# The causal mask of the key scores as selections on GpSimd instead of matmuls in a two-layer vision transformer

## The chip, the cores and the metric

One core of a Trainium2 chip runs the whole program in one launch. The metric is the device time of that launch in microseconds.

## The reference

64 images of 14 x 14 patches become 197 tokens (196 and a class token) of width 192. Then come a causal attention with 12 heads of width 16 and rotated queries and keys, a layer of four experts with one chosen per token, a second causal attention without rotation, and a feed-forward layer. What matters here is in both attentions:

```
scores = einsum('bhqd,bhkd->bhqk', q, k) / sqrt(16)
scores = where(key > query, -inf, scores)     # triu(k=1)
attn   = softmax(scores, axis=-1)
out    = einsum('bhqk,bhkd->bhqd', attn, v)
```

## The kernel before, in words

`attention_phase` runs twice, as a0 (with the patch embedding and the rotation) and as a1 (its input is gathered from the experts' rows by indirect DMAs on GpSimd). Between them are the routing and the experts, behind them the feed-forward layer. The images go in 32 pairs. A pair has 394 tokens, a little over three tiles of 128, which are embedded (a0 only), normalized, transposed and split into parts apart from the pairs.

The stages of a pair are PR (projections), M, O and Y; `pair(s, stage)` gives the pair that is in a stage in step `s`, so a step works on four pairs at once. Each engine has the order of a step written out by hand at the end of its block; there are 36 steps and the engines meet only in semaphores. On TensorE a step is 16 calls of `both(u)`, and between them the projections, embeddings, transposes and products of the other stages.

Scores are computed twice. `row_scores` (banks `ps_b`) puts queries on the partitions, and VectorE takes their maximum per query (`maximum`, L642). GpSimd splits the negated maximum into three bf16 parts (`maxima`, L403 to L411), which TensorE transposes and which a DMA puts as three more rows under the queries. `key_scores` (banks `ps_c`) puts keys on the partitions; with the three rows the maximum is already taken off, and ScalarE writes the exponentials (`exponentials`, L452) straight to SBUF as fp32: keys 0 to 127 of all queries to `probs0[g]` (128 x 12 x 197) and keys 128 to 196 of queries 128 to 196 to `probs1[g]` (69 x 12 x 69), where g is the image of the pair. `weigh_values` (L824, L825) multiplies them with the values.

An image has eight banks, k = 0 to 7 for g = 0 and 8 to 15 for g = 1: six with two heads each of `probs0`, and two with six heads each of `probs1`. Both kinds of scores go through the helper `scores`: one matmul a head (L725) and, at the end, one matmul with the identity that adds -1e9 above the diagonal (L730, from `mask_q` or `mask_k`); that last matmul raises `sk_ps`, for which ScalarE waits. The mask covers 128 columns a head in a bank of two heads (256 in all) and 69 a head in a bank of six (414 in all). In `key_scores` the queries after 127 need no mask against the keys up to 127.

GpSimd's order of a step is: `maxima(o, 1)`, `rotated(i, 0)` and `rotated(i, 1)` (L387, L388, a0 only), `deviation` of each tile (L376 and L379, the reciprocal root of the variance), `third_part(i, 0)` and `third_part(i, 1)` (L394), `maxima(m, 0)`, and the gathers of a1. VectorE's order has `statistics` (L584 to L588), `normalize` (L596 and the copy L598), `rotate` (L618 in a0, L624 in a1), `without_first` (L630, "rest"), `second_part_of_tile` (L605, L607), `divide` (L653, L656) and `residual` (L664) between the maxima. `first_part` and `second_part` are ScalarE's (L462, L476).

On TensorE `project_qk` is L770, `embedding` L746, `transpose_tile` L758, `project_v` L781, `transpose_maxima` L801 and L802, `transpose_outputs` L835, `transpose_normalized` L844 and `project_output` L856. Several of them share the bank `ps_front`, which is free when its last reader is done.

Of the kernel before, what the change touches and what calls it, by code (L numbers as in the profile page):

```python
# [20 lines left out]
P = 128  # L21
# [96 lines left out]
def attention_phase(nc, name, x_dram, h_in, h_out, scratch, w, tables, embed, experts=None):  # L118

    with ExitStack() as ctx:  # L120
        def sb(n, shape, dt=F32):
            return ctx.enter_context(nc.sbuf_tensor(f"{name}_{n}", shape, dt))

        def sem(n):
            return nc.alloc_semaphore(name=f"{name}_{n}")
# [9 lines left out]
        ident = sb("ident", [P, P])  # L135
        ident_b = sb("ident_b", [P, P], BF16)
        mask_q = sb("mask_q", [P, P], BF16)
        mask_k = sb("mask_k", [P, P], BF16)
        wqk = sb("wqk", [P, 4, 2 * D])
        wv = sb("wv", [P, 4, D])  # L140
        w_in = sb("w_in", [P, 2, 3 * D])
# [56 lines left out]
        v_ps, v_done = sem("v_ps"), sem("v_done")  # L198
        sq_ps, max_done, nm_step, nm_done = sem("sq_ps"), sem("max_done"), sem("nm_step"), sem("nm_done")
        mt_ps, mt_done, mrows_in = sem("mt_ps"), sem("mt_done"), sems("mrows_in", 2)  # L200
        sk_ps, exp_done, av_ps, o_done, ot_ps = sem("sk_ps"), sem("exp_done"), sem("av_ps"), sem("o_done"), sem("ot_ps")
        inv_done, on_done, ont_ps, ont_done = sem("inv_done"), sem("on_done"), sem("ont_ps"), sem("ont_done")
        y_ps, hres_in, y_done, y_out = sem("y_ps"), sems("hres_in", 2), sem("y_done"), sems("y_out", 2)

        NS = 8
        NK = 2 * NS
        LATER = 2
        CONSTS = 14
        LN_STEPS = 3
        NM_STEPS = 4  # L210
        HI, MID, LO = range(3)
        Q_SLOTS = (HI, HI, HI, MID, MID, LO)
        K_SLOTS = (HI, MID, LO, HI, MID, HI)
# [132 lines left out]

        @block.gpsimd
        def _(pool):
            setup = [lambda: nc.gpsimd.memset(mask_q[:], 0.0), lambda: nc.gpsimd.memset(mask_k[:], 0.0),
                     lambda: nc.gpsimd.memset(mx[:], 0.0), lambda: nc.gpsimd.memset(neg_half[:], -0.5)]  # L350
            setup += [lambda t=t: nc.gpsimd.memset(t[:], 0.0) for t in h_res]
            setup += [lambda t=t: nc.gpsimd.memset(t[:], 1.0) for t in V]
            setup += [lambda t=t: nc.gpsimd.memset(t[SK:P], 1.0) for t in KT]
            setup += [lambda: nc.gpsimd.affine_select(out=mask_q[:], in_=mask_q[:], compare_op=ALU.is_ge, fill=NEG, base=0,
                                                      pattern=[[-1, P]], channel_multiplier=1),
                      lambda: nc.gpsimd.affine_select(out=mask_k[:], in_=mask_k[:], compare_op=ALU.is_ge, fill=NEG, base=0,
                                                      pattern=[[1, P]], channel_multiplier=-1)]
            for n, fill in enumerate(setup):
                at_least(pool, consts, n)
                fill().then_inc(consts, 1)  # L360
            pool.wait_ge(consts, len(setup))
            assert len(setup) == CONSTS

            def gather(n):
                if embed or n is None:
                    return
                u = n % TILE_BUFS
                at_least(pool, h_ready, n - TILE_BUFS + 1)
                nc.gpsimd.indirect_dma_start(out=gathered[u][0:rows(n)], out_offset=None, in_=y_rows,
                                             in_offset=bass.IndirectOffsetOnAxis(ap=index_all[0:rows(n), n:n + 1], axis=0))\  # L370
                    .then_inc(rows_in[u], 16)

            def deviation(n):
                if n is not None:
                    pool.wait_ge(ln_step, LN_STEPS * n + 2)
                    nc.gpsimd.tensor_scalar_add(veps[:], mv[:, 1:2], EPS).then_inc(veps_done, 1)  # L376
                    pool.wait_ge(veps_done, n + 1)
                    at_least(pool, xn_done, n)
                    nc.gpsimd.tensor_tensor(rstd[:], veps[:], neg_half[:], ALU.pow).then_inc(rstd_done, 1)  # L379

            def rotated(i, j):
                if i is None or not rope:
                    return
                pool.wait_ge(rope_done, 4 * i + 2 * j + 2)
                at_least(pool, rest_done, 2 * (i - 1) + j + 1)
                even, odd = 2 * j, 2 * j + 1
                nc.gpsimd.tensor_tensor(qk[:, even], rq[:, even, 0], rq[:, odd, 1], ALU.subtract).then_inc(qk_done, 1)  # L387
                nc.gpsimd.tensor_tensor(qk[:, odd], rq[:, odd, 0], rq[:, even, 1], ALU.add).then_inc(qk_done, 1)  # L388

            def third_part(i, j):  # L390
                if i is not None:
                    pool.wait_ge(mid_done, 2 * i + j + 1)
                    at_least(pool, written[j][LO], 16 * i)
                    nc.gpsimd.tensor_tensor(parts[:, 2 * j:2 * j + 2, LO], rest[:, 2 * j:2 * j + 2],  # L394
                                            parts[:, 2 * j:2 * j + 2, MID], ALU.subtract).then_inc(lo_done, 1)

            def maxima(i, g):
                if i is None:
                    return
                n = image(i, g)  # L400
                pool.wait_ge(max_done, NK * i + NS * (g + 1))
                at_least(pool, mt_ps, n - 1)
                nc.gpsimd.tensor_scalar_mul(nm[:], mx[:, g], -1.0).then_inc(nm_step, 1)  # L403
                pool.wait_ge(nm_step, NM_STEPS * n + 1)
                nc.gpsimd.tensor_copy(nm_parts[:, g, :, 0], nm[:]).then_inc(nm_step, 1)
                pool.wait_ge(nm_step, NM_STEPS * n + 2)
                nc.gpsimd.tensor_tensor(nm_rest[:], nm[:], nm_parts[:, g, :, 0], ALU.subtract).then_inc(nm_step, 1)
                pool.wait_ge(nm_step, NM_STEPS * n + 3)
                nc.gpsimd.tensor_copy(nm_parts[:, g, :, 1], nm_rest[:]).then_inc(nm_step, 1)
                pool.wait_ge(nm_step, NM_STEPS * n + 4)  # L410
                nc.gpsimd.tensor_tensor(nm_parts[:, g, :, 2], nm_rest[:], nm_parts[:, g, :, 1], ALU.subtract)\  # L411
                    .then_inc(nm_done, 1)

            for n in range(2):
                gather(n)
            for s in range(STEPS):
                i, m, o, v = (pair(s, stage) for stage in (PR, M, O, Y))

                def gather_ahead(n):
                    if tile_at(s, n) is not None and tile_at(s, n) + 2 < TILES:  # L420
                        gather(tile_at(s, n) + 2)
                maxima(o, 1)
                gather_ahead(0)
                rotated(i, 0)
                deviation(tile_at(s, 0))
                gather_ahead(1)
                rotated(i, 1)
                third_part(i, 0)
                deviation(tile_at(s, 1))
                third_part(i, 1)  # L430
                maxima(m, 0)
                gather_ahead(2)
                deviation(tile_at(s, 2))
                gather_ahead(3)
                deviation(tile_at(s, 3))

        @block.scalar
        def _(act):
# [272 lines left out]
        def _(pe):  # L711
# [6 lines left out]
            def scores(bank, k, left, right, depth, first, mask, big):  # L718

                heads, small = score_banks(k)  # L720
                at = k // NS * TOK
                (l0, l1), (r0, r1), m0 = first if small else big
                width = r1 - r0
                for n, hd in enumerate(heads):
                    mm(bank[0:l1 - l0, n * width:(n + 1) * width], left[0:depth, hd, at + l0:at + l1], right[0:depth, hd, at + r0:at + r1],  # L725
                       start=(n == 0), stop=False, skip_group_check=True)
                span = width - m0 if m0 else min(width, l1 - l0)
                out = bank[0:l1 - l0, 0:len(heads) * width].rearrange("p (h q) -> p h q", h=len(heads))[:, :, m0:m0 + span]
                rhs = mask[0:l1 - l0, None, 0:span].broadcast_to([l1 - l0, len(heads), span])
                return mm(out, ident_b[0:l1 - l0, 0:l1 - l0], rhs, start=False, stop=True, skip_group_check=True)  # L730
# [73 lines left out]
            def key_scores(i, k):  # L804
                if i is None:
                    return
                p = i % RING
                if k % NS == 0:
                    pe.wait_ge(mrows_in[k // NS], 16 * (i + 1))
                at_least(pe, exp_done, NK * i + k - 1)  # L810
                scores(ps_c[k % 2], k, KT[p], QT[p], SK + MROWS, ((P, TOK), (P, TOK), 0), mask_k, ((0, P), (0, TOK), 0)).then_inc(sk_ps, 1)

            def weigh_values(i, g):
                if i is None:
                    return
                n = image(i, g)
                pe.wait_ge(exp_done, NK * i + NS * (g + 1))
                pe.wait_ge(v_done, n + 1)
                at_least(pe, ont_done, n)
                values = V[i % RING]  # L820
# [958 lines left out]
```

## Time and profile before

| | |
|---|---|
| median of 3 runs | 3394.2 us (3388.61 to 3395.06) |
| the profiled run | 3394.47 us, span 3392.6 us |
| mean granted clock of TensorE | 0.929 |
| first attention a0 | from the start to about 1210 us |
| second attention a1 | from about 1890 to about 2960 us |
| TensorE matmul busy | 2938.4 us |
| VectorE busy | 1925.0 us |
| ScalarE busy | 1325.6 us |
| GpSimd busy | 936.7 us |

PE is TensorE, DVE VectorE, ACT ScalarE, POOL GpSimd. In a row of a timeline, the first number is the start in us, the second the duration, and a bracket holds the idle time of the engine before the instruction and who ended it. The names after the line are output<-inputs; matmuls are pipelined, so the distance between two starts tells more than a duration.

### The profile page before, as it was taken

Reading aid. Unit: us, or ns where it says so; the run is one execution under the profiler, and the core shown is the slowest. Engines: PE = TensorE matmul, PEld = TensorE weight load, DVE = VectorE, ACT = ScalarE, POOL = GpSimd, SP = SyncE. Lnnn points to the kernel's source line nnn. Section 1 sums busy time; section 2 is a strip of 40 time slices with the busy share of each in tenths; the row PEclk is TensorE's granted clock in tenths of the full one; section 3 lists DMA queues with packets and bytes.
Section 4 is the critical chain, followed back from the end, with each engine's and each line's share of the span. In section 5 each row is a group of like instructions: output and inputs, shape, how many; then the busy total and the mean of one; then the engine's idle time right before and its main releaser. Section 6 shows DMA issues by size and latency. Waiting matters only on the chain. (4 is left out here: it accounts for less than half of the span.)

```text
span 3392.6 us, 73793 instructions
## 1 busy us (share of the span) xinstructions
PE 2938.4 (87%) x27030; PEld 2593.1 (76%) x27030; DVE 1925.0 (57%) x4983; ACT 1325.6 (39%) x2996; POOL 936.7 (28%) x1645
## 2 busy tenths in 40 slices
PE   4889989899899968499999388888888888779999
PEld 3777778787777767499999367777777677679999
DVE  3667667676676657533333266666666666344443
ACT  1344434444344411133333144444445444423333
POOL 4333233233332237400000433333333333100010
PEclk8899999999999965599999679999999999989999
DMA  4666656656666443212121266675666676311111
GB/s 124 137 156 143 151 140 149 156 139 150 148 145 149 96 161 110 89 51 59 57 58 56 64 132 140 143 142 125 143 145 135 131 148 134 87 39 49 49 52 38
DMA packets 323505, 383.31 MB, mean 113 GB/s; under 512 B 57346, under 2 KB 293282, under 8 KB 310914
## 3 DMA queue, kind: packets, MB, share of 16 engines
q1 hardware_dynamic: 308738, 358.08, 45.5%
q0 software_dynamic: 9472, 19.38, 2.2%
q8 instruction: 189, 3.10, 0.4%
q10 hardware_dynamic: 4992, 1.82, 0.3%
q14 instruction: 114, 0.93, 0.1%
HBM read 247.55 MB, written 129.76 MB: 111 GB/s over the span
## 5 line engine op out<-in xcount | busy, mean ns | idle before, releaser
L642 DVE TENSOR_REDUCE a_mx<-a_ps_b 128x2 f32<-128x394 f32 (+1 forms) x1024 | 569.9, 562 | 315.3 <-PE a_ps_b L730 305.5
L452 ACT ACTIVATE a_probs<-a_ps_c 128x394 f32<-128x394 f32 (+1 forms) x1024 | 511.7, 505 | 425.5 <-PE a_ps_c L730 421.9
L770 PE MATMUL a_ps_work<-a_xs,a_wqk 128*96 128x394 f32 x1280 | 308.0, 373 | 119.5 <-DVE a_xs L607 45.2
L725 PE MATMUL a_ps_b<-a_KT,a_QT 96*128 96x197 bf16 (+1 forms) x3072 | 362.6, 228 | 17.8 <-DVE a_mx L642 9.5
L725 PE MATMUL a_ps_c<-a_QT,a_KT 99*128 99x197 bf16 (+1 forms) x3072 | 365.3, 229 | 2.9 <-DMA a_QT<-a_mT 1.5
L770 PEld LDWEIGHTS a_ps_work<-a_xs,a_wqk 128*96 128x96 f32 x1280 | 198.7, 171 | 195.7 <-DVE a_rest L624 71.4
L730 PE MATMUL a_ps_b<-a_mask_q,a_ident_b 128*128 128x256 bf16 (+1 forms) x1024 | 306.1, 299 | 0.0
L730 PE MATMUL a_ps_c<-a_mask_k,a_ident_b 128*128 128x256 bf16 (+1 forms) x1024 | 304.9, 298 | 0.0
L725 PEld LDWEIGHTS a_ps_b<-a_KT,a_QT 96*128 96x128 bf16 (+1 forms) x3072 | 248.2, 110 | 58.5 <-DVE a_mx L642 18.5
L725 PEld LDWEIGHTS a_ps_c<-a_QT,a_KT 99*128 99x128 bf16 (+1 forms) x3072 | 215.6, 109 | 85.0 <-issue 48.9
L394 POOL TENSOR_TENSOR a_parts<-a_rest,a_parts 96x788 bf16<-96x788 f32 x128 | 201.5, 1574 | 222.0 <-ACT a_parts L476 221.7
L746 PE MATMUL a_ps_front<-a_w_tok,a_patches 128*128 128x192 f32 x1188 | 217.4, 334 | 28.6 <-DVE a_wv L571 24.7
L1585 ACT ACTIVATE e_hid<-e_ps_up,e_b 128x384 f32<-128x384 f32 x222 | 129.1, 582 | 273.8 <-PE e_ps_up L1640 230.4
L403 POOL TENSOR_SCALAR a_nm<-a_mx 128x24 f32<-128x24 f32 x128 | 38.7, 302 | 698.6 <-DVE a_mx L642 698.6
L1657 PE MATMUL e_ps_y<-e_w,e_hid 128*128 128x192 f32 x1332 | 226.4, 329 | 1.3 <-ACT e_hid L1585 0.7
L1657 PEld LDWEIGHTS e_ps_y<-e_w,e_hid 128*128 128x128 f32 x1332 | 215.4, 190 | 10.1 <-ACT e_hid L1585 10.1
L746 PEld LDWEIGHTS a_ps_front<-a_w_tok,a_patches 128*128 128x128 f32 x1188 | 198.0, 196 | 30.4 <-issue 30.3
L1044 ACT ACTIVATE f_hid<-f_ps_up,f_b 128x384 f32<-128x384 f32 x198 | 115.3, 582 | 248.1 <-PE f_ps_up L1151 248.1
L1640 PE MATMUL e_ps_up<-e_xT,e_w 128*128 128x384 f32 x1110 | 205.6, 343 | 6.7 <-DVE e_xT L1616 6.7
L1170 PE MATMUL f_ps_y<-f_w,f_hid 128*128 128x192 f32 x1188 | 201.9, 329 | 1.2 <-ACT f_hid L1044 0.7
L1640 PEld LDWEIGHTS e_ps_up<-e_xT,e_w 128*128 128x128 f32 x1110 | 194.6, 190 | 7.1 <-DVE e_xT L1616 7.1
L1170 PEld LDWEIGHTS f_ps_y<-f_w,f_hid 128*128 128x128 f32 x1188 | 192.1, 190 | 9.2 <-ACT f_hid L1044 9.2
(182 smaller groups left out, 5569.3 us busy)
## 6 DMA issues: line engine op xcount, KB each, us to landing
scratch<-a_parts SPq DMA_DIRECT2D x384, 147.8 KB, 4.7
a_QT<-scratch SPq DMA_DIRECT2D x384, 147.8 KB, 4.7
a_KT<-scratch SPq DMA_DIRECT2D x384, 147.8 KB, 4.1
a_patches<-in_patches SPq DMA_DIRECT2D x99, 480.0 KB, 5.0
h_attn<-a_y SPq DMA_DIRECT2D x128, 96.0 KB
e_x<-sorted_x SPq DMA_DIRECT2D x37, 288.0 KB, 2.8
sorted_y<-e_y SPq DMA_DIRECT2D x37, 288.0 KB, 2.2
f_h<-h_attn SPq DMA_DIRECT2D x33, 288.0 KB, 3.0
```

What stands on the lines that cost most here:

```text
L394: nc.gpsimd.tensor_tensor(parts[:, 2 * j:2 * j + 2, LO], rest[:, 2 * j:2 * j + 2], parts[:, 2 * j:2 * j + 2, MID], ALU.subtract).then_inc( ...
L452: nc.scalar.activation(dst[:, heads[0]:heads[0] + n], ps_c[k % 2][0:size, 0:n * width].rearrange("p (h q) -> p h q", h=n), ACT.Exp, scale= ...
L642: nc.vector.tensor_reduce(mx[0:size, g, t, heads[0]:heads[0] + n], ps_b[k % 2][0:size, 0:n * width].rearrange("p (h q) -> p h q", h=n), AX ...
L725: mm(bank[0:l1 - l0, n * width:(n + 1) * width], left[0:depth, hd, at + l0:at + l1], right[0:depth, hd, at + r0:at + r1], start=(n == 0), ...
L730: return mm(out, ident_b[0:l1 - l0, 0:l1 - l0], rhs, start=False, stop=True, skip_group_check=True)
L746: last = mm(ps_front[:, 0:D], patches[u][:, c * P:(c + 1) * P], w_tok[:, c], start=(c == 0), stop=(c == PC - 1))
L770: last = mm(ps_work[0:KC, 0:G], wqk[:, ws, c * KC:(c + 1) * KC].bitcast(F32R), xs[:, x, at:at + G].bitcast(F32R), start=(n == 0), stop=(n ...
L1044: nc.scalar.activation(hid[p % 2][:, m], ps_up[m % UP_BANKS][:, 0:TS], ACT.Gelu_apprx_tanh, bias=b1[:, m:m + 1]).then_inc(gelu_done, 1)
L1170: last = mm(ps_y[:, k // 2, (k % 2) * D:(k % 2 + 1) * D], hid[p % 2][:, m, k * P:(k + 1) * P], w2[:, m], start=(m == 0), stop=(m == HC - 1))
L1585: nc.scalar.activation(hid[p][:, m], ps_up[m % UP_BANKS][:, 0:TS], ACT.Gelu, bias=b1[p][:, m:m + 1])\
L1640: last = mm(ps_up[m % UP_BANKS][:, 0:TS], w1[p][:, ws, m * P:(m + 1) * P].bitcast(F32R), xT[p][:, xs].bitcast(F32R), start=(n == 0), stop= ...
L1657: last = mm(ps_y[:, k // 2, (k % 2) * D:(k % 2 + 1) * D], hid[p][:, m, k * P:(k + 1) * P], w2[p][:, m], start=(m == 0), stop=(m == HC - 1))
```

## The change

The matmul with `mask_k` is gone, and so are the mask and its two setup instructions. Where `scores` gets no mask, its last score matmul ends the group and raises the semaphore. The row scores keep their mask.

GpSimd sets the exponentials above the diagonal to zero in place, in three `affine_select` an image, six a pair: `causal_weights(i, g, n)` with n = 0 for heads 0 to 5 of `probs0`, n = 1 for heads 6 to 11 (both 128 x 6 x 128) and n = 2 for `probs1` (69 x 12 x 69). Each waits for the exponentials of its banks. `weigh_values` waits for the new semaphore `causal` (three an image) in place of the exponentials.

```diff
+            def causal_weights(i, g, n):
+                if i is not None:
+                    exps, probs = ((3, probs0[g][:, 0:6, 0:P]), (6, probs0[g][:, 6:HEADS, 0:P]), (NS, probs1[g][:]))[n]
+                    pool.wait_ge(exp_done, NK * i + NS * g + exps)
+                    nc.gpsimd.affine_select(out=probs, in_=probs, compare_op=ALU.is_ge, fill=0.0, base=0,
+                                            pattern=[[0, probs.shape[1]], [1, probs.shape[2]]], channel_multiplier=-1)\
+                        .then_inc(causal, 1)
...
+                causal_weights(v, 1, 2)
                 maxima(o, 1)
                 gather_ahead(0)
                 rotated(i, 0)
                 deviation(tile_at(s, 0))
+                causal_weights(o, 0, 0)
                 gather_ahead(1)
                 rotated(i, 1)
+                causal_weights(o, 0, 1)
                 third_part(i, 0)
                 deviation(tile_at(s, 1))
+                causal_weights(o, 0, 2)
                 third_part(i, 1)
                 maxima(m, 0)
                 gather_ahead(2)
                 deviation(tile_at(s, 2))
+                causal_weights(o, 1, 0)
                 gather_ahead(3)
                 deviation(tile_at(s, 3))
+                causal_weights(o, 1, 1)
...
+                    last = mm(bank[0:l1 - l0, n * width:(n + 1) * width], left[0:depth, hd, at + l0:at + l1],
+                              right[0:depth, hd, at + r0:at + r1], start=(n == 0), stop=(mask is None), skip_group_check=True)
+                if mask is None:
+                    return last
...
-                scores(ps_c[k % 2], k, KT[p], QT[p], SK + MROWS, ((P, TOK), (P, TOK), 0), mask_k, ((0, P), (0, TOK), 0)).then_inc(sk_ps, 1)
+                scores(ps_c[k % 2], k, KT[p], QT[p], SK + MROWS, ((P, TOK), (P, TOK), 0), None, ((0, P), (0, TOK), 0)).then_inc(sk_ps, 1)
...
-                pe.wait_ge(exp_done, NK * i + NS * (g + 1))
+                pe.wait_ge(causal, SELECTS * (n + 1))
```

## Rows read from the trace of the kernel before

**Rows 1.** Page, part 1: busy time and share of the span, by engine
```profile
PE 2938.4 (87%) x27030; PEld 2593.1 (76%) x27030; DVE 1925.0 (57%) x4983; ACT 1325.6 (39%) x2996; POOL 936.7 (28%) x1645
```

**Rows 2.** Windows: length; busy us of PE, PEld, DVE, ACT, POOL; clock; DMA
```profile
200.00:1200.00 1000.00, 909.81 (x9936) 784.96 (x9928) 669.73 (x1476) 439.62 (x1033) 311.27 (x614) 0.99 0.62 142
...
2200.00:2900.00 700.00, 618.08 (x6992) 506.86 (x6994) 448.36 (x1150) 343.45 (x857) 251.19 (x477) 0.96 0.66 137
```

**Rows 3.** Waits of TensorE in 200:1200 us, first phase (total, times, longest)
```profile
PE a_ps_front L801 <- DVE a_h L584: 24.7, 27, 0.9
...
PE a_ps_work L770 <- DVE a_rq L618: 22.7, 52, 0.5
...
PE a_ps_work L770 <- DVE a_xs L607: 21.5, 27, 0.8
...
PE a_ps_front L781 <- DVE a_y L664: 11.8, 28, 0.8
```

**Rows 4.** Waits of TensorE in 2200:2900 us, second phase
```profile
PE a_ps_work L770 <- DVE a_rest L624: 28.0, 43, 0.7
...
PE a_ps_o L844 <- DVE a_ON L656: 24.3, 22, 1.2
```

**Rows 5.** Timeline, start and duration: a key mask, the next, a rotation
```profile
716.09 0.28 PE L730 MATMUL a_ps_c<-a_mask_k,a_ident_b 128*128 128x256 bf16 x1
...
716.21 0.34 PE L725 MATMUL a_ps_b<-a_KT,a_QT 96*128 96x197 bf16 x2
...
717.58 0.97 DVE L618 TENSOR_TENSOR a_rq<-a_ps_work,a_turn 96x788 f32<-96x788 f32 x1
```

**Rows 6.** Timeline: from the second embedding to the first value projection
```profile
722.73 2.12 PE L746 MATMUL a_ps_front<-a_w_tok,a_patches 128*128 128x192 f32 x12
...
724.88 0.36 DVE L584 TENSOR_TENSOR a_h<-a_ps_front,a_patches 128x192 f32<-128x192 f32 x1 [0.93 <-PE a_ps_front L746]
...
726.28 0.56 POOL L379 TENSOR_TENSOR a_rstd<-a_veps,a_neg_half 128x1 f32<-128x1 f32 x1
...
727.09 0.97 DVE L630 TENSOR_TENSOR a_rest<-a_qk,a_parts 96x788 f32<-96x788 f32 x1
...
729.21 0.56 DVE L664 TENSOR_TENSOR a_y<-a_ps_front,a_h_res 128x384 f32<-128x384 f32 x1
...
729.82 1.25 PE L781 MATMUL a_ps_front<-a_wv,a_xs 128*128 128x192 f32 x10
```

**Rows 7.** Timeline: from the third deviation to the transposed outputs
```profile
737.91 0.57 POOL L379 TENSOR_TENSOR a_rstd<-a_veps,a_neg_half 128x1 f32<-128x1 f32 x1
...
738.51 0.38 DVE L596 TENSOR_SCALAR a_xn<-a_h,a_mv,a_rstd 128x192 f32<-128x192 f32 x1 [0.54 <-POOL a_rstd L379]
...
738.92 0.20 DVE L598 COPY a_xn<-a_xn 128x64 f32<-128x64 f32 x1
...
740.52 0.55 PE L844 MATMUL a_ps_o<-a_ident,a_ON 128*96 128x128 f32 x4
```

**Rows 8.** Timeline, second phase: the transposes wait for VectorE
```profile
2506.48 0.55 PE L844 MATMUL a_ps_o<-a_ident,a_ON 128*96 128x128 f32 x4 [1.10 <-DVE a_ON L656]
```

**Rows 9.** Timeline: GpSimd and VectorE instructions that meet, warm-up and steady state
```profile
62.13 1.71 DVE L630 TENSOR_TENSOR a_rest<-a_qk,a_parts 96x788 f32<-96x788 f32 x1 [0.79 <-ACT a_parts L462]
...
62.97 0.94 POOL L376 TENSOR_SCALAR a_veps<-a_mv 128x1 f32<-128x1 f32 x1
...
720.85 0.94 POOL L387 TENSOR_TENSOR a_qk<-a_rq 96x394 f32<-96x394 f32 x1 [2.80 <-DVE a_rq L618]
...
721.09 0.76 DVE L598 COPY a_xn<-a_xn 128x64 f32<-128x64 f32 x1
```

**Rows 10.** Lines of GpSimd by form: count, busy, mean ns of one
```profile
L352 POOL MEMSET a_V<- 128x1536 f32 x6 | 8.3, 1379 | 0.3
...
L351 POOL MEMSET a_h_res<- 128x384 f32 x4 | 1.7, 418 | 0.2
...
L356 POOL TENSOR_SCALAR_AFFINE_SELECT a_mask_k<-a_mask_k 128x128 bf16<-128x128 bf16 x2 | 0.6, 292 | 0.3
```

More of the change, by code:

```diff
@@ L137, in attention_phase @@
         mask_q = sb("mask_q", [P, P], BF16)
-        mask_k = sb("mask_k", [P, P], BF16)
         wqk = sb("wqk", [P, 4, 2 * D])
@@ L200, in attention_phase @@
         mt_ps, mt_done, mrows_in = sem("mt_ps"), sem("mt_done"), sems("mrows_in", 2)
-        sk_ps, exp_done, av_ps, o_done, ot_ps = sem("sk_ps"), sem("exp_done"), sem("av_ps"), sem("o_done"), sem("ot_ps")
+        sk_ps, exp_done, causal, av_ps, o_done, ot_ps = sem("sk_ps"), sem("exp_done"), sem("causal"), sem("av_ps"), sem("o_done"), sem("ot_ps")
         inv_done, on_done, ont_ps, ont_done = sem("inv_done"), sem("on_done"), sem("ont_ps"), sem("ont_done")
@@ L207, in attention_phase @@
         LATER = 2
-        CONSTS = 14
+        CONSTS = 12
         LN_STEPS = 3
         NM_STEPS = 4
+        SELECTS = 3
         HI, MID, LO = range(3)
@@ L348, in _ @@
         def _(pool):
-            setup = [lambda: nc.gpsimd.memset(mask_q[:], 0.0), lambda: nc.gpsimd.memset(mask_k[:], 0.0),
+            setup = [lambda: nc.gpsimd.memset(mask_q[:], 0.0),
                      lambda: nc.gpsimd.memset(mx[:], 0.0), lambda: nc.gpsimd.memset(neg_half[:], -0.5)]
@@ L354, in _ @@
             setup += [lambda: nc.gpsimd.affine_select(out=mask_q[:], in_=mask_q[:], compare_op=ALU.is_ge, fill=NEG, base=0,
-                                                      pattern=[[-1, P]], channel_multiplier=1),
-                      lambda: nc.gpsimd.affine_select(out=mask_k[:], in_=mask_k[:], compare_op=ALU.is_ge, fill=NEG, base=0,
-                                                      pattern=[[1, P]], channel_multiplier=-1)]
+                                                      pattern=[[-1, P]], channel_multiplier=1)]
             for n, fill in enumerate(setup):
@@ L724, in scores @@
                 for n, hd in enumerate(heads):
-                    mm(bank[0:l1 - l0, n * width:(n + 1) * width], left[0:depth, hd, at + l0:at + l1], right[0:depth, hd, at + r0:at + r1],
-                       start=(n == 0), stop=False, skip_group_check=True)
+                    last = mm(bank[0:l1 - l0, n * width:(n + 1) * width], left[0:depth, hd, at + l0:at + l1],
+                              right[0:depth, hd, at + r0:at + r1], start=(n == 0), stop=(mask is None), skip_group_check=True)
+                if mask is None:
+                    return last
                 span = width - m0 if m0 else min(width, l1 - l0)
```

## The prediction

> **What bounds the kernel now.** I read the busy shares first, then windows of the steady stretches, then the waits of TensorE, then the timeline of one pair. TensorE is busy 87% of the span, GpSimd 28% [rows 1]: it looks as if any matmul removed is time gained and GpSimd has room. The windows say the same at first: in the first attention phase TensorE is busy 910 of 1000 us at a granted clock of 0.99, in the second 618 of 700 [rows 2]. But its remaining idle time is not scattered. In the first phase it is almost all in four waits for VectorE, most of them once a pair (27 or 28 times; a pair takes some 34.5 us) [rows 3]; in the second two more stand out [rows 4]. So a pair is a relay: stretches in which TensorE sets the pace, and stretches in which a serial chain through ScalarE, VectorE and GpSimd does, with TensorE filling in score banks beside it. A matmul that is removed counts only in the first kind. I therefore went through one pair of each phase and asked for each of the 16 key masks which kind it lies in.
>
> **Removed: 16 mask matmuls a pair.** From the start of a key mask of 256 columns to the next matmul it is 0.12 us, read to 0.01 (0.11 to 0.12) [rows 5]; I take 0.115, and for the four 414-column ones 0.115 x 414/256 = 0.185. That is 12 x 0.115 + 4 x 0.185 = 2.12 us a pair, 64 pairs: 136 us if all of it counted.
>
> First phase, score bank by score bank:
> - Banks 0, 1 and 4 lie beside chains (last slice of the normalized tile to the first projection; projection, rotation, next projection) for which TensorE already waits [rows 3]. Nothing. Bank 3: the rotation after it starts at 717.58 with no idle time of VectorE before it [rows 5]; VectorE comes from the statistics and is as late as the projection. Nothing. Bank 2 lies ahead of the embedding matmuls that start that chain: 0.115.
> - Banks 5 and 6 lie ahead of the second embedding, which ends at 724.85. From there VectorE runs without a gap: h, statistics, maximum, division, rest, second part, maximum, residual, to 729.77, and the value projection starts at 729.82 [rows 6]. Banks 5 and 6 count (0.115 + 0.185 = 0.30), 7 to 10 lie beside the chain: nothing.
> - Bank 11 is ahead of the transpose of the second tile: 0.115. From that transpose a chain leads through h, GpSimd's reciprocal root (to 738.48), the normalization, its copy, a maximum and the division to the transposes at 740.52, which start as the division ends [rows 7], and through the residual to the second value projection, for which TensorE waits now [rows 3]. Banks 12, 13, 14: nothing.
> - Bank 15 is ahead of the last maximum, behind which the last slices wait: 0.185.
>
> Sum 0.715 us a pair, 22.9 us for 32 pairs. In the second phase there is no embedding; the four projections are one chain (TensorE, ScalarE, VectorE; rest is waited for [rows 4]), so banks 1 to 4 give nothing, and of 5 to 10 only 5. That leaves 5, 11 and 15: 0.115 + 0.115 + 0.185 = 0.415, 13.3 us for 32 pairs. Together 36 us of the 136.
>
> The memset and the selection that built the key mask go too, at both starts: under 1 us, beside the weight loads. Taken as 0.
>
> **Added: six selections a pair, in place, on fp32.** Four are 128 x 768, two are 69 x 828. The trace has only one of 128 elements, 0.292 us; GpSimd's memsets grow by (1379 - 418)/(1536 - 384) = 0.834 ns an element [rows 10]. Bounds: 0.29 us if nothing grew, 0.292 x 6 = 1.75 us if all did. I take one pass at the memset's slope, because both write each element once: 0.292 + 640 x 0.834 ns = 0.82 us (0.88 for 828). Busy time: 4 x 0.82 + 2 x 0.88 = 5 us a pair, beside 311 us in 1000 us, some 11 us a pair, now [rows 2]: there is room.
>
> The Trainium skill ("GPSIMD Engine Reference", section Performance versus the Vector engine) gives 1.03 cycles of 1.2 GHz an element for a light loop body and 1.8 for the best ordinary loop; that would be an estimated 0.84 or 1.25 us for 768 elements. No row here decides between the two.
>
> Queued behind each selection and its new wait for ScalarE are the rotations, third parts, maxima and deviations of GpSimd. The selections lie in its gaps: 2.80 us idle before the rotated rows [rows 9]. Those for exponentials 0 to 2 and 3 to 5 end before the rotation and the third part are due; the one for 6 and 7 pushes the third part by under 1 us, whose reader is a DMA of the next pair. The values are weighed behind the value projection, at 729.82 + 1.25 [rows 6], some 2 us after the selection for 6 and 7 ends: the new wait of TensorE for it costs 0, and if GpSimd ran later than that it would cost the difference.
>
> **The cost: the path that GpSimd shares with VectorE.** Two instructions that met show it. In the warm-up a two-input rest took 1.71 us instead of 0.97 (the 0.97 in [rows 6]), and the one-element GpSimd instruction issued meanwhile took 0.94. In steady state the copy of 0.20 us [rows 7] took 0.76 beside a GpSimd subtraction and ended 0.06 us after it [rows 9]. One waits for the other to end, and short one-input GpSimd work is included. PSUM reads of VectorE don't do this. Now the selection for exponentials 8 to 10 stands right behind the third tile's reciprocal root, the instruction that releases the normalization and its copy [rows 7]. It starts some 0.1 us after the normalization, as the subtraction did, and the copy waits for it: 0.56 us was lost to an instruction of 0.88, so 0.50 to one of 0.82. Bounds: 0 and, at 1.75, 1.43 us. This is on the chain to the transposes in both phases: they start as it ends in the one [rows 7], and wait 1.10 us for it in the other [rows 8]. 64 x 0.50 = 32 us. The Trainium skill ("GPSIMD Engine Reference", section Specifications) names this contention for VectorE's two-port and two-input instructions; by that rule alone, the normalization and copy are affected and the PSUM readers aren't, as the rows show.
>
> **Sum.** 36 - 32 = 4 us less. The profiled run took 3394.47 us with a span of 3392.6, and the median is 3394.2; the difference is nothing here. Forecast 3390 us.
>
> **Rivals.**
> 1. No collision, or a short selection: if it is nearer 0.55 us than 0.82, the copy loses 0.23 (15 us): 3394 - 36 + 15 = 3373; if the path isn't held at all, 3394 - 36 = 3358. For: only instructions with bigger GpSimd tiles are seen holding off a copy. Against: the 0.94 us of a one-element instruction [rows 9].
> 2. Slower by a second collision: the selection for exponentials 6 and 7 gets the path ahead of the second rest (727.09 [rows 6]). GpSimd's second reciprocal root ends at 726.84 [rows 6] and stays there relative to the projections, since a third part comes before it; the rest starts 0.25 us later now, and moves some 0.30 us forward (banks 5 and 6). So the rest should be first by about 0.05 us. If it isn't, the residual and the value projection come 0.8 us later in each pair of the first phase: +26, so 3390 + 26 = 3416. It decides at 0.1 us.
> 3. Slower by a slow selection: at 1.25 us the copy loses 0.93, 64 x 0.43 = +27 us: 3417; at 1.75 it would be 3390 + 60 = 3450.
> 4. The matmuls count in full: 3394 - 136 = 3258. Against it stand the waits of [rows 3] and [rows 4].
>
> **How the numbers follow.** Forecast case 0.45, from 3380 to 3400 by itself; rival 1 0.22; rival 2 0.15; rival 3 0.15; rival 4 0.03. What a measurement of this kernel tells from no change is 0.2%, 6.8 us. Of the forecast case, 0.16 lies below that and 0.04 above. Faster: 0.22 + 0.03 + 0.16 = 0.41. Slower: 0.15 + 0.15 + 0.04 = 0.34. Same: 0.25. The range leaves out rival 4 and the far part of rival 3: 3356 to 3424.
>
> **What would show it.** Right: selections of 0.8 to 0.9 us; the copy of the third tile at 0.6 to 0.8 us instead of 0.20 in both phases; TensorE's waits for the division at about 0.8 us a pair in the first phase where it has none now, and up from 1.10 in the second; its busy time some 130 us lower or more with nearly the same span. Wrong: second rests of 1.7 us (rival 2), selections over 1.1 us (rival 3), copies at 0.20 (rival 1), or waits for VectorE that don't grow (rival 4).

## The result and the profile after

| | before | after |
|---|---|---|
| median | 3394.63 us | 3499.26 us |
| profiled run, span | 3392.6 us | 3496.3 us |
| mean granted clock | 0.929 | 0.891 |
| GpSimd busy | 936.7 us | 1321.7 us |
| first phase, first to last residual | 163.1 to 1207.9: 1044.8 us | 165.0 to 1237.4: 1072.4 us |
| second phase, first to last residual | 2030.2 to 2956.1: 925.9 us | 2068.6 to 3060.6: 992.0 us |

The ratio is 1.0314, with a 95% interval of 1.0296 to 1.0332: 3.1% slower, and outside of the range. Of the 103.7 us between the two spans, 27.6 lie in the first phase, 66.1 in the second, and most of the rest between the two (822.3 and 831.2 us), where the second phase's first steps run too. The code that was removed and added is nearly the same in both phases, so already this split needs a reason.

The page after, busy time by engine and the group of the selections:

```profile
PE 2935.1 (84%) x26006; PEld 2565.5 (73%) x26006; DVE 2019.2 (58%) x4983; ACT 1313.7 (38%) x2996; POOL 1321.7 (38%) x2025
...
L416 POOL TENSOR_SCALAR_AFFINE_SELECT a_probs<-a_probs 128x768 f32<-128x768 f32 (+1 forms) x384 | 392.4, 1029 | 331.3 <-ACT a_probs L464 331.1
```

A thousand matmuls fewer, and TensorE is as busy as before, in a longer span. Its stretches, with the columns of [rows 2]:

```profile
200.00:1200.00 1000.00, 872.97 (x9164) 739.36 (x9163) 689.18 (x1457) 419.99 (x1000) 499.85 (x773) 0.96 0.61 141
2200.00:2900.00 700.00, 579.69 (x6153) 469.82 (x6150) 464.34 (x1079) 314.35 (x795) 347.31 (x571) 0.88 0.63 129
```

The clock went from 0.99 to 0.96 in the first phase and from 0.96 to 0.88 in the second: the same matmuls take longer. The waits of TensorE over the whole run; the first row is the kernel before, the others are the changed one:

```profile
PE a_ps_o L844 <- DVE a_ON L656: 34.1, 30, 1.9
...
PE a_ps_o L858 <- DVE a_ON L668: 116.0, 58, 3.0
...
PE a_ps_work L784 <- DVE a_rest L636: 44.1, 74, 1.3
PE a_ps_work L784 <- DVE a_xs L619: 43.5, 61, 1.5
...
PE a_ps_o L838 <- POOL a_probs L416: 3.8, 2, 1.9
```

The waits for the slices and the rest are much as in the kernel before. What stands out is the wait for the division, L858 for `a_ON`: it was 34.1 us in all before and is 116.0 now, and its longest went from 1.9 to 3.0 us. It is the wait ahead of the transposes of the divided outputs, [rows 7, 8]. The same place in the timeline, first phase:

```profile
753.71 0.58 POOL L377 TENSOR_TENSOR a_rstd<-a_veps,a_neg_half 128x1 f32<-128x1 f32 x1
...
754.24 1.71 POOL L416 TENSOR_SCALAR_AFFINE_SELECT a_probs<-a_probs 128x768 f32<-128x768 f32 x2
754.32 0.91 DVE L608 TENSOR_SCALAR a_xn<-a_h,a_mv,a_rstd 128x192 f32<-128x192 f32 x1 [0.55 <-POOL a_rstd L377]
...
755.27 0.73 DVE L610 COPY a_xn<-a_xn 128x64 f32<-128x64 f32 x1
...
757.40 0.55 PE L858 MATMUL a_ps_o<-a_ident,a_ON 128*96 128x128 f32 x4 [1.32 <-DVE a_ON L668]
```

This answers [rows 7]. The reciprocal root ends at 754.29. The selection was already issued at 754.24, ahead of the normalization, and "x2" says that the next one, for exponentials 11 to 13, follows without a gap, to 755.95. The normalization takes 0.91 us instead of 0.38 and the copy 0.73 instead of 0.20: each waits for one selection, 0.53 us each. TensorE waits 1.32 us where it had waited for nothing. In the second phase:

```profile
2607.42 0.58 POOL L377 TENSOR_TENSOR a_rstd<-a_veps,a_neg_half 128x1 f32<-128x1 f32 x1
...
2607.96 1.70 POOL L416 TENSOR_SCALAR_AFFINE_SELECT a_probs<-a_probs 128x768 f32<-128x768 f32 x2
...
2608.03 0.92 DVE L608 TENSOR_SCALAR a_xn<-a_h,a_mv,a_rstd 128x192 f32<-128x192 f32 x1 [0.42 <-POOL a_rstd L377]
...
2608.98 0.73 DVE L610 COPY a_xn<-a_xn 128x64 f32<-128x64 f32 x1
...
2611.11 0.89 PE L858 MATMUL a_ps_o<-a_ident,a_ON 128*96 128x128 f32 x4 [2.70 <-DVE a_ON L668]
...
2612.08 2.16 PE L795 MATMUL a_ps_front<-a_wv,a_xs 128*128 128x192 f32 x10
```

Here the wait was 1.10 us [rows 8] and is 2.70 now. And the value projection behind it takes 2.16 us, which takes 1.25 in [rows 6]. The windows around this place show why; the number before the last two is the granted clock. The last two rows look closer at the wait itself:

```profile
2602.00:2606.00 4.00, 4.00 (x73) 3.45 (x71) 2.00 (x5) 2.48 (x8) 2.25 (x6) 1.00 0.68 121
2606.00:2610.00 4.00, 2.42 (x24) 2.02 (x21) 3.41 (x8) 1.01 (x2) 2.48 (x4) 1.00 0.87 176
2610.00:2614.00 4.00, 2.89 (x16) 2.85 (x17) 1.96 (x6) 0.86 (x3) 0.00 (x0) 0.52 0.91 133
2614.00:2618.00 4.00, 3.52 (x24) 2.83 (x23) 1.96 (x6) 1.39 (x3) 1.00 (x1) 0.50 0.67 208
2618.00:2622.00 4.00, 3.78 (x18) 2.41 (x18) 1.06 (x2) 0.99 (x3) 1.19 (x5) 0.50 0.04 14
2622.00:2626.00 4.00, 3.19 (x21) 2.49 (x18) 2.97 (x8) 2.15 (x5) 2.51 (x4) 0.78 0.35 87
...
2608.50:2610.00 1.50, 0.00 (x0) 0.00 (x0) 1.47 (x3) 0.18 (x1) 1.17 (x2) 1.00 0.66 149
2610.00:2611.00 1.00, 0.00 (x0) 0.00 (x0) 0.97 (x5) 0.00 (x0) 0.00 (x0) 0.56 0.93 170
```

The clock falls to 0.50, the lower level of 1.2 GHz, inside the wait: at about 2610.1, when TensorE had done nothing for 1.7 of the 2.70 us. It stays there for more than ten microseconds, in which TensorE is soon busy again for 3.5 us and more of 4. The Trainium skill ("TensorE: Matmul & The Clock Gate", section HAM oscillation — how this bites in real kernels) describes a kernel whose bursts of matmuls each start at half the clock, because TensorE waits for DMAs between them. The trace agrees that a wait between matmuls is followed by half the clock; the waits there are longer than the 2.70 us here. The same wait isn't followed by a long stretch at the lower clock in every pair, as the next table shows.

The distance from pair to pair makes it countable. I take the starts of the second image's residual; these are the regular pairs, without those with a fourth tile (42 and 37 us before) and the ends:

```
                first phase      second phase
before          34.9             30.1 and 31.3, about half each
after           35.0, some 36.8  31.0, 33.7 and 34.4
```

The wait ahead of the transposes is as regular: in nearly all pairs, none before and 1.3 us after in the first phase, 1.1 and 2.7 us in the second.

VectorE's and GpSimd's groups, by form. The first two rows are the normalization and the copy of the kernel before:

```profile
L596 DVE TENSOR_SCALAR a_xn<-a_h,a_mv,a_rstd 128x192 f32<-128x192 f32 x198 | 96.6, 488 | 42.1 <-POOL a_rstd L379 41.8
L598 DVE COPY a_xn<-a_xn 128x64 f32<-128x64 f32 x198 | 61.2, 309 | 6.8
...
L608 DVE TENSOR_SCALAR a_xn<-a_h,a_mv,a_rstd 128x192 f32<-128x192 f32 x198 | 155.1, 783 | 42.3 <-POOL a_rstd L377 42.0
...
L610 DVE COPY a_xn<-a_xn 128x64 f32<-128x64 f32 x198 | 92.1, 465 | 6.8
...
L642 DVE TENSOR_TENSOR a_rest<-a_qk,a_parts 96x788 f32<-96x788 f32 x64 | 72.4, 1131 | 1.0 <-ACT a_parts L474 1.0
```

```profile
L416 POOL TENSOR_SCALAR_AFFINE_SELECT a_probs<-a_probs 128x768 f32<-128x768 f32 x256 | 241.5, 953 | 46.6 <-ACT a_probs L464 46.5
...
L416 POOL TENSOR_SCALAR_AFFINE_SELECT a_probs<-a_probs 69x828 f32<-69x828 f32 x128 | 151.0, 1180 | 284.7 <-ACT a_probs L464 284.7
```

The holding off goes both ways. The first rest of a pair delays the selection for exponentials 3 to 5, and the second one the selection for 6 and 7, which starts in the same hundredth of a microsecond:

```profile
743.00 1.82 POOL L416 TENSOR_SCALAR_AFFINE_SELECT a_probs<-a_probs 69x828 f32<-69x828 f32 x1
...
743.00 0.97 DVE L642 TENSOR_TENSOR a_rest<-a_qk,a_parts 96x788 f32<-96x788 f32 x1
```

Here the rest keeps its 0.97 us and the selection takes 1.82 instead of 1.00.

### The profile page after: what moved, and what is told of

Its sections match the earlier page's. It is cut to its first block and busy times, and to the rows that moved or that the text cites. A ratio compares the mean times of both kernels' runs of the same rounds, so it can differ in the third digit from the quotient of the medians.

```text
span 3496.3 us, 72124 instructions
## 1 busy us (share of the span) xinstructions
PE 2935.1 (84%) x26006; PEld 2565.5 (73%) x26006; DVE 2019.2 (58%) x4983; ACT 1313.7 (38%) x2996; POOL 1321.7 (38%) x2025
## 3 DMA queue, kind: packets, MB, share of 16 engines
q10 hardware_dynamic: 4992, 1.82, 0.2%
## 5 line engine op out<-in xcount | busy, mean ns | idle before, releaser
L416 POOL TENSOR_SCALAR_AFFINE_SELECT a_probs<-a_probs 128x768 f32<-128x768 f32 (+1 forms) x384 | 392.4, 1029 | 331.3 <-ACT a_probs L464 331.1
L784 PE MATMUL a_ps_work<-a_xs,a_wqk 128*96 128x394 f32 x1280 | 356.6, 418 | 118.7 <-DVE a_rest L636 44.1
L737 PE MATMUL a_ps_b<-a_KT,a_QT 96*128 96x197 bf16 (+1 forms) x3072 | 384.3, 239 | 28.4 <-DVE a_mx L654 20.7
L737 PE MATMUL a_ps_c<-a_QT,a_KT 99*128 99x197 bf16 (+1 forms) x3072 | 385.9, 238 | 2.5 <-ACT a_probs L464 2.0
L784 PEld LDWEIGHTS a_ps_work<-a_xs,a_wqk 128*96 128x96 f32 x1280 | 231.4, 198 | 206.2 <-DVE a_rest L636 68.2
L744 PE MATMUL a_ps_b<-a_mask_q,a_ident_b 128*128 128x256 bf16 (+1 forms) x1024 | 325.0, 317 | 0.0
L737 PEld LDWEIGHTS a_ps_c<-a_QT,a_KT 99*128 99x128 bf16 (+1 forms) x3072 | 225.3, 114 | 96.6 <-issue 58.9
L737 PEld LDWEIGHTS a_ps_b<-a_KT,a_QT 96*128 96x128 bf16 (+1 forms) x3072 | 235.8, 118 | 48.7 <-DVE a_mx L654 32.6
L760 PEld LDWEIGHTS a_ps_front<-a_w_tok,a_patches 128*128 128x128 f32 x1188 | 201.9, 199 | 30.5 <-issue 30.4
L838 PE MATMUL a_ps_o<-a_probs,a_V 128*32 128x197 f32 x3072 | 197.6, 343 | 5.2 <-POOL a_probs L416 3.8
```

What stands on the lines that cost most here:

```text
L416: nc.gpsimd.affine_select(out=probs, in_=probs, compare_op=ALU.is_ge, fill=0.0, base=0, pattern=[[0, probs.shape[1]], [1, probs.shape[2]]] ...
L737: last = mm(bank[0:l1 - l0, n * width:(n + 1) * width], left[0:depth, hd, at + l0:at + l1], right[0:depth, hd, at + r0:at + r1], start=(n ...
L760: last = mm(ps_front[:, 0:D], patches[u][:, c * P:(c + 1) * P], w_tok[:, c], start=(c == 0), stop=(c == PC - 1))
L784: last = mm(ps_work[0:KC, 0:G], wqk[:, ws, c * KC:(c + 1) * KC].bitcast(F32R), xs[:, x, at:at + G].bitcast(F32R), start=(n == 0), stop=(n ...
L838: mm(out, values[:, g, 0, hd], probs0[g][:, hd], start=True, stop=True, tile_position=(0, q0))
```

## The experiments

In each, only what the diff shows differs from the changed kernel, unless the text names another. The pair distances are read as above, from each kernel's own trace.

### The two selections moved

```diff
-                deviation(tile_at(s, 2)); causal_weights(o, 1, 0)
+                causal_weights(o, 1, 0)       # ahead of gather_ahead(2), deviation(tile_at(s, 2))
-                deviation(tile_at(s, 3)); causal_weights(o, 1, 1)
-                causal_weights(v, 1, 2)
+                causal_weights(v, 1, 2); causal_weights(v, 1, 1)
```

> The changed kernel with its two selections behind the third tile's reciprocal root put elsewhere: the one for exponentials 8 to 10 ahead of the third deviation, the one for 11 to 13 to the start of the next step, behind the one for 14 and 15. Theory A (the two hold off the normalization and its copy by 0.54 + 0.53 us a pair, the longer stall of TensorE lowers its clock, and both together are what the change costs): the copies are back at 0.20 us, the clock of the second phase at 0.96 to 0.98, and the time is what the removed matmuls give by my banks, 3394 - 36 = 3358 us, between 3340 and 3375. Rival B (it is the mere GpSimd load or the new wait of TensorE for the selections, wherever they stand): it stays within 20 us of the changed kernel, 3480 to 3520.

Measured: 3390.7 us, ratio to the kernel before 0.9995 (0.9986 to 1.0005). No change from before, and 3.1% faster than the changed kernel with the same six selections. Its trace:

```profile
L608 DVE TENSOR_SCALAR a_xn<-a_h,a_mv,a_rstd 128x192 f32<-128x192 f32 x198 | 124.4, 628 | 42.7 <-POOL a_rstd L377 42.4
...
L610 DVE COPY a_xn<-a_xn 128x64 f32<-128x64 f32 x198 | 62.4, 315 | 6.8
```

The copy's mean is back at 0.315 us (0.309 before), the normalization's at 0.628 (0.488 before). The mean hides that the third tile's normalization is at 0.38 us again in both phases. What is left above 0.488 are the first and second tiles' of the second phase, 0.87 and 0.66 us, one beside a selection and one beside a third part that a selection has pushed back. Nothing waits for those: a pair with them and one without any selection both take 29.9 us (below). Theory A holds in its cause: it isn't the load of GpSimd, nor the wait of TensorE for the selections. The clock of the second phase came out at 0.95, a little under what I had expected. And 3391 isn't 3358: 33 us of the gain that I had counted are missing. The next kernels account for most of it: the removed matmuls are worth 18 us less than I had said, and here, where two selections stand in the next step, the last pair of each phase is 15.5 us behind the one before it instead of 8.9, 13 us in all.

### Only the second one moved

```diff
-                causal_weights(o, 1, 1)
-                causal_weights(v, 1, 2)
+                causal_weights(v, 1, 2); causal_weights(v, 1, 1)
```

> Only the selection for exponentials 11 to 13 is moved to the start of the next step; the one for 8 to 10 stays behind the third reciprocal root. Theory A: the normalization is still held off by 0.54 us, the copy is back at 0.20 us. Without a change of clock that gives 3358 + 64 x 0.54 = 3393 us; if the clock still falls in the second phase, up to 3440. Rival B: near the changed kernel, 3480 to 3520.

Measured: 3461.03 us (four runs from 3451.02 to 3478.53), 1.0206 (1.0166 to 1.0246).

```profile
L608 DVE TENSOR_SCALAR a_xn<-a_h,a_mv,a_rstd 128x192 f32<-128x192 f32 x198 | 155.5, 785 | 42.3 <-POOL a_rstd L377 42.0
...
L610 DVE COPY a_xn<-a_xn 128x64 f32<-128x64 f32 x198 | 62.5, 315 | 6.8
```

The copy is free and the normalization is still held off, as expected; the time lies 21 us above the upper end that I gave. The pairs say why: 34.4 us in the first phase, half a microsecond over the kernel above (33.9), which is the one hold-off. In the second most are 30.5 or 34.1, at a granted clock of 0.87 (2200 to 2900 us): more than half fall into the low clock, with a single hold-off. So the cost in time isn't in proportion to the hold-off.

### No selections

The selections and the waits for them are gone, so the key scores aren't masked at all.

```diff
-                causal_weights(...)             # all six
-                pe.wait_ge(causal, SELECTS * (n + 1))
+                pe.wait_ge(exp_done, NK * i + NS * (g + 1))
```

> The changed kernel without the six selections and their waits: no mask on the key scores at all, so the weights above the diagonal stay in the sums. It shows what the removed matmuls are worth. Theory A with my banks: 36 us, so 3358 us, clock as before. If the relay view is wrong and all counts: 3394 - 136 = 3258. Rival C (TensorE with less work loses its clock by that alone): a mean clock under 0.91 and 3394 us or more.

Measured: 3372.89 us, 0.9943 (0.9926 to 0.996). Removing 1024 matmuls that would add up to 136 us gives 17 or 18.

```profile
200.00:1200.00 1000.00, 871.38 (x9522) 741.68 (x9512) 673.57 (x1517) 435.27 (x1038) 316.85 (x623) 0.98 0.63 146
2200.00:2900.00 700.00, 582.60 (x6594) 475.84 (x6591) 446.43 (x1127) 335.95 (x848) 242.11 (x462) 0.94 0.66 135
```

First phase: pairs of 33.9 us instead of 34.9. Second phase: 29.9 in some and 30.8 to 31.2 in the others, on average no better than before, at a clock of 0.94 where before had 0.96. Rival C fails by its own numbers (the mean clock is 0.922, the time under 3394 us), but its mechanism is there in part: with less work to fill the wait, TensorE waits 1.6 us for the division in the pairs of the second phase instead of 1.1, and loses its clock in more of them than before.

### The key masks put back

```diff
-                scores(ps_c[k % 2], k, ..., None, ((0, P), (0, TOK), 0))
+                scores(ps_c[k % 2], k, ..., mask_k, ((0, P), (0, TOK), 0))
```

> The changed kernel with the key mask matmuls put back beside the selections, so only work is added to the kernel before. Theory A: the same two hold-offs, so TensorE waits for the division 0.3 us a pair less than in the changed kernel (its masks 13 and 14 fill it), the time is 3394 + 64 x 1.07 = 3462 us plus what the clock costs, at most 3530. Rival C (the removal lowers the clock): the clock stays as in the kernel before, 0.93, and the time at or under 3462.

Measured: 3503.86 us, 1.0324 (1.0302 to 1.0345). Under the selections, the removal of all the masks is worth some 5 us of 136, less than the intervals of the two ratios (1.0324 and 1.0314) tell apart.

```profile
L611 DVE TENSOR_SCALAR a_xn<-a_h,a_mv,a_rstd 128x192 f32<-128x192 f32 x198 | 155.4, 785 | 42.4 <-POOL a_rstd L380 42.1
...
L613 DVE COPY a_xn<-a_xn 128x64 f32<-128x64 f32 x198 | 92.3, 466 | 6.8
L645 DVE TENSOR_TENSOR a_rest<-a_qk,a_parts 96x788 f32<-96x788 f32 x64 | 88.5, 1384 | 1.0 <-ACT a_parts L477 1.0
```

The same two hold-offs. The first phase's clock stays at 0.99, and its pairs take 36.3 us: 34.9 + 1.07, and 0.3 more. Here the rest takes 1.384 us on average instead of 1.122 (before) or 1.131 (after):

```profile
749.86 0.99 POOL L419 TENSOR_SCALAR_AFFINE_SELECT a_probs<-a_probs 69x828 f32<-69x828 f32 x1
...
750.13 1.54 DVE L645 TENSOR_TENSOR a_rest<-a_qk,a_parts 96x788 f32<-96x788 f32 x1
```

That is the second collision of my rival 2, with the selection first and the second rest held off to 1.54 us; it happens where TensorE hasn't moved forward, and didn't happen in the changed kernel.

Rival C is refuted as the whole cause: the mean clock falls to 0.913 with all the masks in place, and the time is far over 3462 us. But the second phase's clock (2200 to 2900 us), 0.91, lies between the 0.96 before and the 0.88 of the changed kernel, so the removal lowers it further. That is part of why so little is left of the 136 us: from first to last residual, the changed kernel is 17.8 us shorter in the first phase (1072.4 instead of 1090.2) and 7.5 us longer in the second (992.0 instead of 984.5).

### TensorE kept busy in the stall, in the changed kernel

Two row score matmuls are repeated with the same operands and nothing else is changed. They are those of call 14, `both(14)`; since the row scores run two banks behind, this is row score bank 12, with two heads. Where the expectations here and below say row score bank 14, they mean this one.

```diff
-                for n, hd in enumerate(heads):
+                for n, hd in list(enumerate(heads)) * (1 + again):
...
-                    row_scores(...)
+                    row_scores(..., again=(4 if rope else 8) if u == 14 else 0)
```

> The changed kernel, with the two score matmuls of row score bank 14 repeated (4 more times in the first phase, 8 in the second: 0.7 and 1.4 us of useless TensorE work in the stall of 1.32 and 2.70 us ahead of the transposes of the divided outputs). Nothing else waits for less. Clock theory (the long stall lowers TensorE's clock to half for some 10 us, and that costs 1.8 us in some pairs of the first phase and about 3 us in most of the second): the pairs of 36.8 us become 35.0, those of 33.7 and 34.4 about 31.0, the granted clock of the second phase goes from 0.88 to 0.97, and the time falls by 50 to 75 us, to 3425 to 3450. Rival (the clock is only a sign; the hold-off of 1.07 us and TensorE's load make the time): the added work makes no difference or adds to it, 3495 or more.

Measured: 3445.07 us, 1.0168 (1.0151 to 1.0185). Useless work, 54 us faster.

```profile
200.00:1200.00 1000.00, 881.17 (x9647) 753.28 (x9639) 694.16 (x1470) 429.40 (x1027) 506.55 (x788) 0.99 0.61 142
2200.00:2900.00 700.00, 599.53 (x6660) 491.48 (x6658) 476.21 (x1108) 321.23 (x816) 355.37 (x584) 0.93 0.64 133
```

The clock rose from 0.96 to 0.99 and from 0.88 to 0.93 (I had expected 0.97). In the first phase only two pairs are left at 36.6, the others are 35.0; in the second half are at 31.0 and half still at 33.7, since 1.3 us of the stall remain. The hold-offs are unchanged (means of 0.783 and 0.465 us, as in the changed kernel). It is the clock, and it is worth at least these 54 us.

### The same with the selections moved, and in the kernel before

As above, with `again=(1 if rope else 5)` in the kernel with both selections moved, and `(0 if rope else 4)` in the kernel before.

> The kernel with both selections moved, and the same repetition in bank 14 (once in the first phase, 5 times in the second, 0.9 us in a stall of up to 1.9 us). Clock theory: its second phase, now at 0.95 with pairs of 29.9 to 31.2 us, has 29.9 us in every pair: 27 x 0.8 = 20 us less, 3370. Rival: 3390 or more.

> The kernel before with 4 repetitions in bank 14 of the second phase alone (0.7 us in a stall of 1.10 us). It shows what the same repair is worth without the change. Clock theory: the pairs of 31.3 us become 30.1, half of 27 pairs, 16 us less, 3376. Rival: no difference, 3390.

Measured: 3364.63 us, 0.9929 (0.9915 to 0.9943), and 3373.67 us, 0.9953 (0.9939 to 0.9968). Their windows of the second phase, in this order:

```profile
2200.00:2900.00 700.00, 597.64 (x7033) 490.15 (x7033) 471.32 (x1139) 342.38 (x871) 369.35 (x613) 0.98 0.65 135
```

```profile
2200.00:2900.00 700.00, 629.37 (x7326) 520.59 (x7325) 453.32 (x1159) 348.55 (x872) 248.48 (x474) 0.99 0.67 139
```

Both have nearly full clock. In the kernel before, all regular pairs of the second phase take 30.1 us; the 31.3 are gone. In the other all but three take 29.9 or 30.0. That shows what the key masks did in the second phase beside masking: with them a pair is 30.1 us, without 29.9, so they cost 0.2 us a pair. And since the kernel with neither masks nor selections had 0.94 where the kernel before has 0.96, their work helped to hold the clock.

### The selection waits for the copy

The order on GpSimd is that of the changed kernel.

```diff
+                    if behind is not None:
+                        pool.wait_ge(xn_done, behind + 1)
...
-                causal_weights(o, 1, 0)
+                causal_weights(o, 1, 0, tile_at(s, 2))
```

> The changed kernel, only that the selection for exponentials 8 to 10 waits until the third tile's copy is done, so that neither selection can hold off the normalization or the copy. The order on GpSimd is as in the changed kernel. Theory A: normalization and copy at 0.38 and 0.20 us again, time as with the selections moved, 3375 to 3395. Rival (place in the order or GpSimd load): 3440 or more.

Measured: 3382.3 us, 0.9976 (0.9964 to 0.9987). A single wait more on GpSimd takes back the 105 us and a little more.

```profile
755.90 0.38 DVE L610 TENSOR_SCALAR a_xn<-a_h,a_mv,a_rstd 128x192 f32<-128x192 f32 x1 [0.54 <-POOL a_rstd L377]
...
756.58 0.87 POOL L418 TENSOR_SCALAR_AFFINE_SELECT a_probs<-a_probs 128x768 f32<-128x768 f32 x1 [0.72 <-DVE a_xn L612]
...
L610 DVE TENSOR_SCALAR a_xn<-a_h,a_mv,a_rstd 128x192 f32<-128x192 f32 x198 | 123.9, 626 | 42.2 <-POOL a_rstd L377 41.9
...
L612 DVE COPY a_xn<-a_xn 128x64 f32<-128x64 f32 x198 | 62.9, 318 | 6.8
```

The third tile's normalization is at 0.38 us and its copy at 0.20 in both phases; the means of 0.626 and 0.318 us are as with the selections moved, for the same reason, and so are the pairs of 33.9 and 29.9 to 31.2 us. Order and load are those of the changed kernel; only the meeting is gone. The kernel is 8 us faster than the one with the selections moved, whose last pairs are slower (15.5 us in both phases; here 9.8 and 13.4).

### Both repairs, and the ceiling

The kernel that waits for the copy, and the one without selections, both with `again=(1 if rope else 5)` in call 14. The second again leaves the key scores unmasked.

> The two repairs together: the selection for exponentials 8 to 10 waits for the third tile's copy, and bank 14 of the row scores is repeated (1 more time in the first phase, 5 in the second). Clock theory and theory A: pairs of 34.0 and 29.9 us throughout, so 20 to 25 us under the kernel that only waits for the copy (3382): 3360, about 0.9% under the kernel before and 0.3 to 0.4% under the kernel before with the repetition (3374). Rival: no better than 3374.

> The kernel without any selection (the key scores are not masked at all), with the same repetition in bank 14. It gives what the removed matmuls are worth when the clock doesn't fall: clock theory says pairs of 33.9 and 29.9 us, 3373 - 22 = 3351 us, against 3374 for the kernel before with its repetition, so 23 us for 64 pairs. My banks said 36. Rival: it stays at 3373.

Measured: 3361.6 us, 0.9931 (0.9914 to 0.9947), and 3351.85 us, 0.9893 (0.9878 to 0.9908). The first is 0.7% under the kernel before and 3.9% under the changed one; it can't be told from the kernel with the selections moved and filled (3364.63). The second shows what the removed matmuls are worth with the clock nearly held: it is 22 us under the kernel before with its own repetition (3373.67), or 20 us by the two ratios, 0.9893 and 0.9953. It isn't quite a ceiling: in its second phase the clock is 0.97 against 0.99, and six regular pairs still take 30.8 to 31.0 us.

The selections as such cost 10 us by the medians (the profiled runs lie only 4.5 us apart). Part of that is at the end of each phase, where a GpSimd selection is the last to be ready for the values and TensorE waits 1.9 us for it (the row L838 for `a_probs` above), and the last pair is 13.6 and 9.8 us behind the one before it instead of 8.7 in both phases.

## Why the prediction was wrong

- **The relay view** of a pair held. 1024 matmuls gave 18 us, or 20 to 22 with the clock nearly held, and not 136. My 36 was wrong by phase: in the regular pairs the first phase gives 1.0 us (I had 0.715), the second 0.2 (I had 0.415). That the two add up to 1.2, near my 1.13, is luck, since one error makes up for the other. In the run even that didn't arrive. From the kernel before with its repetition to the one without selections with its own, the first phase is 20.7 us shorter from first to last residual (1022.4 instead of 1043.1) and the second 3.4 us longer (913.5 instead of 910.1): six of its regular pairs are in the low clock, and its pairs with a fourth tile take 36.8 and 37.1 us instead of 35.8 and 36.5. (A pair of the first phase takes 34.9 us, not the 34.5 that I had read.)
- First phase: I had left out bank 3, because VectorE was as late as the projection there. In the kernel without selections and with the repetition, the second embedding starts 12.01 us after the first projection instead of 12.52 before, so banks 2, 3, 5 and 6 count (3 x 0.115 + 0.185 = 0.53), beside 11 and 15. From there to the value projection it is 7.11 instead of 7.09 us, and from the second tile's transpose to the transposes of the divided outputs 5.43 instead of 5.42, as I had said of these chains.
- Second phase: banks 11 and 5 don't count. I compare the kernel before with its repetition and the one without selections with its own. From the first value projection to the second tile's transpose it is 3.21 us instead of 3.32, and the chain behind it is as much longer, 5.72 instead of 5.60; about bank 5 it is the same (8.75 instead of 8.84, then 8.04 instead of 7.94). In the kernel before ScalarE copies the outputs, does exponential bank 11 and then the tile, with no gap:

```profile
2530.91 0.33 ACT L502 COPY a_OT<-a_ps_o 128x197 f32<-128x197 f32 x1
...
2531.12 0.52 ACT L452 ACTIVATE a_probs<-a_ps_c 128x394 f32<-128x394 f32 x1
...
2531.51 0.39 ACT L516 CAST a_xs<-a_ps_work 128x256 fp32r<-128x256 f32 x1
```

  That the tile's transpose, although earlier, gains nothing because its copy waits for ScalarE is my reading of these rows, and no run tried it. Bank 15 is what is left, 0.185, near the 0.2 measured.
- **The price of a selection** was nearly right: 0.82 and 0.88 us forecast, 0.85 to 0.88 and 1.00 measured where nothing holds it off. Rival 3 was wrong; the selections over 1.1 us (1.60 and 1.82 in the first phase) are those that wait for a rest.
- **The hold-off** was the first step that failed: the term 64 x 0.50 = 32 us should have been 64 x 1.06 = 68. That GpSimd holds off the normalization and the copy and not VectorE's readers of PSUM was right: all 128 rotations took 0.97 us, before and after. I wrote that the selection "starts some 0.1 us after the normalization", as a subtraction had, and so only the copy waits. It is issued 0.08 us before it, since it waits for nothing and the normalization waits for a semaphore; and I had not seen that exponentials 11 to 13 would be ready, so that a second one stands right behind. VectorE meets both: 0.53 + 0.53 = 1.06 us a pair instead of 0.50. It adds up in the pairs that keep their clock: 33.9 + 1.07 = 35.0 in the first phase and 29.9 + 1.07 = 31.0 in the second, as measured.
- **The clock** was the second, and the larger one. The sum had no term for it: I looked at how long TensorE would wait (I had forecast "up from 1.10") and priced the wait at its own length. In the second phase the wait grew from 1.1 to 2.7 us, by some 0.5 from the missing masks (1.6 without selections) and 1.07 from the hold-offs. Such a wait cost 2.7 us more behind it: pairs of 33.7 instead of 31.0. The repetition, which changes nothing else, gives back 54 us.
- Together: 64 x 1.07 = 68 us of hold-offs, 54 us or more of clock, some 10 us of selections, less about 20 us for the matmuls, is 112 us; measured 104.6.
- **Rival 1** (no collision) was wrong, the means above show it. **Rival 2** (the second rest) was wrong for the changed kernel, 1.131 us on average and 0.97 in the row above, and right for the one that keeps the masks. My margin of 0.05 us was less than my readings can tell: the rest and the selection start together at 743.00. **Rival 4** was wrong. Of the signs that I named, the hold-off of 0.6 to 0.8 us was expected of the copy alone, and "TensorE's busy time some 130 us lower" failed plainly: it fell by 3 us. With a thousand matmuls fewer, that alone points to slower matmuls, and so to the clock.

## What to carry to other kernels

- A removed matmul is worth its time only where TensorE sets the pace; ahead of a wait it makes that wait longer, and a wait that grows is priced by its own length only as long as the clock behind it stays. Ask which of TensorE's waits the change makes longer, and read the granted clock in small windows behind the longest ones that are there already.
- Work that is moved to GpSimd should not stand right behind the instruction that releases a VectorE instruction which GpSimd holds off (here a normalization and a copy between SBUF tiles) if a chain leads on from it. Let it wait for that instruction's end; here this one wait was worth 117 us (3499 to 3382). Away from the chain the same hold-off cost nothing: 0.87 and 0.66 us instead of 0.38 in the second phase, with pairs of 29.9 us all the same.

## What the runs showed that I had not expected

- Useless matmuls made all five kernels that got them faster: 3499 to 3445, 3391 to 3365, 3382 to 3362, 3373 to 3352 and, with no change to masks at all, 3391 to 3374 us. TensorE's granted clock of the second phase rose from 0.88 to 0.93, from 0.95 to 0.98, from 0.95 to 0.97, from 0.94 to 0.97 and from 0.96 to 0.99.
- One hold-off of 0.54 us cost 70 us in all (3391 to 3461), the second one 38 more (3461 to 3499).
- A selection of 12 x 69 elements takes 1.00 us, one of 6 x 128 takes 0.86 to 0.88: more than the 8% of elements between them.
